# Expert rows weighted in the expert loop and added to the output by indirect accumulating writes, in place of a combine stage

**Profile.** One profiled execution on the slowest core, in us unless ns is written; L12 is line 12 of the kernel. 1 busy time (PEld: TensorE's weight loads), 2 busy tenths in 40 slices (PEclk: granted clock), 3 DMA queues, 4 the chain that ended last, 5 costly groups with the idle time before them and its releaser, 6 DMA issues. The chain is left out here.

```text
span 2347.1 us, 40949 instructions
## 1 busy us (share of the span) xinstructions
PE 1805.5 (77%) x9801; PEld 1315.1 (56%) x9802; DVE 1330.8 (57%) x2746; ACT 603.9 (26%) x1139; POOL 1257.8 (54%) x1220
## 2 busy tenths in 40 slices
PE   2770789889899999999997999997923999999200
PEld 1660455555555556565655777776612888878100
DVE  3788444444445555555556999996631444444354
ACT  0754111111111111111112222222612666656100
POOL 0221777777777777777773555554674111120575
PEclk9999999999999999999998999999965999999655
DMA  4305777777777777777773333332475666656687
GB/s 157 128 0 219 232 230 235 231 229 234 234 233 232 231 232 233 229 234 233 233 219 107 115 113 107 107 112 85 159 277 195 206 201 201 201 165 189 206 269 233
DMA packets 181010, 451.10 MB, mean 192 GB/s; under 512 B 24846, under 2 KB 25871, under 8 KB 180987
## 3 DMA queue, kind: packets, MB, share of 16 engines
q0 software_dynamic: 80128, 263.26, 37.7%
q1 hardware_dynamic: 80418, 149.13, 19.0%
q10 hardware_dynamic: 20440, 38.45, 4.4%
HBM read 339.11 MB, written 111.63 MB: 192 GB/s over the span
## 5 line engine op out<-in xcount | busy, mean ns | idle before, releaser
L1449 POOL DMA_INDIRECT gathered<-gather_table,src_now x784 | 756.4, 965 | 288.6 <-issue 274.9
L1483 PE MATMUL ps_sum<-gathered,one_hot 128*128 128x512 f16 x1952 | 458.6, 382 | 85.3 <-DMA gathered<-gather_table,src_now 44.9
L1569 DVE TENSOR_SCALAR one_hot<-iota,tile_start,dst_col 128x128 bf16 x976 | 247.8, 338 | 242.4 <-issue 242.3
L1483 PEld LDWEIGHTS ps_sum<-gathered,one_hot 128*128 x1952 | 175.7, 98 | 329.8 <-issue 147.1
L1557 DVE TENSOR_TENSOR acc<-acc,ps_sum x245 | 168.4, 687 | 245.7 <-PE ps_sum L1483 243.7
L138 PE MATMUL ps_qv<-w_qkv_thi,xn_tlo 128*128 128x512 f32 x392 | 172.2, 439 | 0.0
L138 PE MATMUL ps_qv<-w_qkv_thi,xn_thi 128*128 128x512 f32 x392 | 154.9, 395 | 0.0
L243 POOL TENSOR_TENSOR acc<-proj_t,g 128x512 f32 (+1 forms) x49 | 63.5, 1295 | 170.3 <-DVE g L361 170.3
L138 PE MATMUL ps_qv<-w_qkv_tlo,xn_thi 128*128 128x512 f32 x392 | 154.5, 394 | 0.0
L965 DVE TENSOR_TENSOR s_tlo<-s,s_thi 128x256 fp32r<-128x256 f32 x106 | 70.1, 665 | 132.6 <-ACT s_thi L929 132.6
L866 POOL DMA_INDIRECT chosen<-expert_rows,place_now x98 | 103.6, 1057 | 37.2 <-issue 19.2
(11 more groups left out here) (306 smaller groups left out, 4208.9 us busy)
## 6 DMA issues: line engine op xcount, KB each, us to landing
rows<-sorted_rows SPq DMA_DIRECT2D x55, 512.0 KB, 3.6
expert_rows<-y SPq DMA_DIRECT2D x53, 512.0 KB, 3.0
gathered<-gather_table,src_now POOLq DMA_INDIRECT x784, 3.8
q_rows<-q ACTq DMA_DIRECT2D x49, 256.0 KB, 3.8
proj_rows<-q_rows SPq DMA_DIRECT2D x49, 256.0 KB, 2.7
x_rows<-acc SPq DMA_DIRECT2D x49, 256.0 KB, 2.0
x_e<-x_rows SPq DMA_DIRECT2D x49, 256.0 KB, 3.2
x_rows_b<-in_x SPq DMA_DIRECT2D x48, 256.0 KB, 4.1
```

The source lines that it names most:

```text
L1449: pool.indirect_dma_start(ring[:, g, e, :, :].rearrange("p a d -> p (a d)"), None, table, bass.IndirectOffsetOnAxis(src_now[b][:, g * GE + ...
L1483: last = pe.matmul(ps_sum[:, half, :], one_hot[:, half, e, :], ring[:, g, e, part, :], start=e == 0 and part == 0, stop=e == GE - 1 and pa ...
L1569: last = dve.tensor_scalar(one_hot[:, half, e, :], iota[:, :], start, dst_col[:, bass.ds(at * GE + e, 1)], ALU.add, ALU.is_equal)
```

**Timings so far.**

- median time: 2346.09 us
- profiled execution: its own time: 2348.75 us
- profiled execution: span in the trace: 2347.1 us
- mean granted TensorE clock: 0.936 of full speed
- busy: TensorE, VectorE, ScalarE, GpSimd: 77%, 57%, 26%, 54%
- DRAM read, written: 339.11 MB, 111.63 MB

**Task.**

```python
xn = layernorm(x)                                  # 6250 x 512
top_logits, top_idx = top_k(xn @ Wg, 2)            # Wg 512 x 8
top_w = softmax(top_logits)
combine = sum(one_hot(top_idx, 8) * top_w[..., None], axis=-2)
out = 0
for e in range(8):
    h = silu(xn @ W1[e]) @ W2[e]                   # 512 x 256, 256 x 512
    out = out + combine[:, e:e + 1] * h
x = x + out
```

**Modification.** Each sorted row carries four more values: its row number, its best expert and the gap of its two logits (2064 bytes instead of 2048). `mix` stores `x2` straight into the output. In the expert loop ScalarE and VectorE work out each row's weight (a Tanh per pair) and apply it where `y` is copied from PSUM. `y` has four slots, two for experts with even numbers and two for odd ones, and GpSimd issues two indirect DMAs per pair that add the 256 rows to the output. It hands a slot on after the other slot of the same expert has landed; between experts it waits for everything. An expert with an odd number of pairs begins with one more slot turn, whose rows go to spare rows behind the output. The weights are split on ScalarE and VectorE in the first pair of each expert, ahead of the next one. The loads of `x2`, the store and gather of `expert_rows`, the combine stage and the last stores are gone. ScalarE's function table is loaded once, by hand, at the kernel's start.

```diff
+META = 4
+DW = D + META
+SLOTS = 4
+OUT_ROWS = NT * P + 4 * P + SLOTS * 2 * P
...
-                    sp.dma_start(x2_rows[bass.ds(t * P, P), :], acc[:, t, :]).then_inc(x2_stored, 16)
+                    sp.dma_start(out[bass.ds(t * P, P), :], acc[:, t, 0:D]).then_inc(x2_stored, 16)
...
+                    act.preload_act_table_set("silu_and_others")
...
             def _(pool):
...
+                def add_rows(slot, sets):
+                    for n in (0, 1):
+                        if sets is not None:
+                            pool.wait_ge(y_set[n], sets)
+                            settle(pool)
+                        pool.indirect_dma_start(out, bass.IndirectOffsetOnAxis(tokens[:, slot, n:n + 1], 0),
+                                                y[:, slot, n, :], None, compute_op=ALU.add).then_inc(y_added[slot], 16)
+
+                for slot in range(SLOTS):
+                    add_rows(slot, None)
+                    pool.reg_mov(landed[slot], 32)
+                for slot in range(SLOTS):
+                    pool.wait_ge(y_added[slot], 32)
+                pool.sem_inc(y_free, 2)
+
+                def use_slot(slot, other):
+                    sets = pool.snap(ready, min_val=1, max_val=PAIRS + 1)
+                    pool.wait_ge(tokens_set, sets + 1)
                     settle(pool)
...
+                    add_rows(slot, sets)
+                    pool.reg_add(landed[slot], landed[slot], 32)
+                    pool.reg_add(ready, sets, 1)
+                    all_landed(other)
+                    to_trash(other).then_inc(y_free, 1)
+
+                def expert(e, b):
+                    pool.reg_mov(ready, of_expert(pool, 3, e, 1, PAIRS + 1))
+                    with pool.Fori(0, of_expert(pool, 1, e, 1, PAIRS)):
+                        use_slot(2 * b, 2 * b + 1)
+                        use_slot(2 * b + 1, 2 * b)
+                    all_landed(2 * b + 1)
+                    to_trash(2 * b + 1)
...
             def _(act):
...
+                def pair(g, use, b, following=None):
+                    act.wait_ge(meta_copied, g + 1)
+                    act.wait_ge(weight_set, g + 1)
+                    act.activation(squashed[:, bass.ds(g % 2, 1), :].rearrange("p a n -> p (a n)"),
+                                   meta[:, bass.ds(g % 4, 1), :, 2].rearrange("p a n -> p (a n)"), ACT.Tanh,
+                                   scale=0.5).then_inc(squashed_set, 1)
                     for f in range(FC):
...
                     for n in (0, 1):
                         high_x(g + 1, n)
+                    if following is not None:
+                        high_weights(*following)
                     act.wait_ge(y_ready, 2 * g + 1)
-                    act.wait_ge(y_stored, 16 * g + 16)
-                    act.copy(y[:, 0, :], ps_y[0][:, :]).then_inc(y_set[0], 1)
...
+                    act.wait_ge(y_free, use + 2)
+                    act.wait_ge(weight_set, g + 2)
+                    act.activation(y[:, bass.ds(use % 2 + 2 * b, 1), 0, :].rearrange("p a d -> p (a d)"), ps_y[0][:, :], ACT.Copy,
+                                   scale=weight[:, 0:1]).then_inc(y_set[0], 1)
...
             def _(dve):
...
+                def pair(g, use, b, following=None):
+                    now = bass.ds(g % 4, 1)
+                    copy_meta(g + 1, bass.ds((g + 1) % 4, 1))
+                    dve.wait_ge(squashed_set, g + 1)
+                    dve.wait_ge(y_set[0], g + 1)
+                    dve.wait_ge(y_free, use + 2)
+                    dve.wait_ge(meta_copied, g + 1)
+                    dve.tensor_copy(tokens[:, bass.ds(use % 2 + 2 * b, 1), :], meta[:, now, :, 0]).then_inc(tokens_set, 1)
+                    dve.tensor_scalar(side[:, :], meta[:, now, :, 1].rearrange("p a n -> p (a n)"),
+                                      pair_mark[:, bass.ds(g, 1)], 0.5, ALU.is_equal, ALU.subtract).then_inc(weight_step, 1)
+                    dve.wait_ge(weight_step, 2 * g + 1)
+                    dve.tensor_tensor(side[:, :], side[:, :], squashed[:, bass.ds(g % 2, 1), :].rearrange("p a n -> p (a n)"),
+                                      ALU.mult).then_inc(weight_step, 1)
+                    dve.wait_ge(weight_step, 2 * g + 2)
+                    dve.tensor_scalar(weight[:, :], side[:, :], 0.5, None, ALU.add).then_inc(weight_set, 1)
                     for f in range(FC):
                         dve.wait_ge(s_hi_set, FC * g + f + 1)
                         dve.tensor_tensor(s_t[1][:, f, :], s[:, f, :], s_t[0][:, f, :].bitcast(F32), ALU.subtract
                                           ).then_inc(s_lo_set, 1)
                     for n in (0, 1):
                         low_x(g + 1, n)
+                    if following is not None:
+                        low_weights(*following)
...
```

More of the change, by code:

```diff
@@ L71 @@
 assert ET * P >= E and ER <= P and NT % 2 == 1 and GPT == 4 and EREST > 0 and NT % XPARTS == 0
-assert NT % CHUNK == 0 and CHUNK % 2 == 1 and REGION >= NT * P + 2 * P
+assert NT % CHUNK == 0 and CHUNK % 2 == 1 and REGION >= NT * P + 4 * P
 def node_tiles(eng, body):
@@ L405, in route @@
         picked_before = sb("picked_before", [P, NEXP], BF16)
[L406 to L409, removed]
+        place = sb("place", [P, NT, 2], I32)
         falling = sb("falling", [P, NEXP], F32)
@@ L643, in picks @@
                     these = bass.ds(k * CHUNK, CHUNK)
-                    dve.tensor_tensor(gap[:, these], best[:, :], next_best[:, :], ALU.subtract).then_inc(gap_set, 1)
-                    for to, one_hot in zip(all_picks, (first, second)):
-                        dve.tensor_copy(to[:, these, :], one_hot[:, :, :])
+                    dve.tensor_tensor(acc[:, these, D + 2], best[:, :], next_best[:, :], ALU.subtract).then_inc(gap_set, 1)
+                    dve.tensor_copy(acc[:, these, D + 1], best_no[:, :]).then_inc(mark_set, 1)
                     dve.wait_ge(picked_set, k + 1)
@@ L690, in _ @@
                 step(dve.tensor_copy(pairs[:, :], pairs_j[:, :]))
-                step(dve.tensor_scalar(pairs[:, :], pairs[:, :], 1.0, None, ALU.max))
+                step(dve.tensor_scalar(pairs[:, :], pairs[:, :], 2.0, None, ALU.max))
                 ends, reach, k = pairs, 1, 0
@@ L728, in _ @@
[L728 to L737, removed]
+                step(dve.tensor_copy(pair_row[:, :], pair_start[0:1, :]))
@@ new lines, in _ @@
+                step(dve.tensor_reduce(ends_passed[:, :], reached[:, :, :], AX_X, ALU.add))
+                step(dve.tensor_scalar(pair_mark[:, :], ends_passed[:, :], -1.0, float(NEXP), ALU.mult, ALU.add))
+                step(dve.tensor_scalar(pairs_i[:, :], pairs[:, :], 1.0, None, ALU.add))
+                step(dve.tensor_single_scalar(pairs_j[:, :], pairs_i[:, :], 1, ALU.arith_shift_right))
+                couples, odd, lead = (slice(n * NEXP + 1, (n + 1) * NEXP + 1) for n in (1, 2, 3))
@@ new lines, in _ @@
+                step(dve.tensor_copy(total[:, :], pairs_j[:, :]))
+                step(dve.tensor_copy(bounds[:, couples], total[0:1, :]))
+                step(dve.scalar_tensor_tensor(shift[:, :], total[:, :], 2.0, pairs[:, :], ALU.mult, ALU.subtract))
+                step(dve.tensor_copy(bounds[:, odd], shift[0:1, :]))
+                step(dve.tensor_tensor(total[:, :], starts[:, :], shift[:, :], ALU.subtract))
+                step(dve.tensor_scalar(bounds[:, lead], total[0:1, :], 2.0, None, ALU.add))
@@ L743, in experts @@
+    return bounds, pair_row, pair_mark, raw, raw_loaded
+def experts(nc, sb_in, ps_in, sem, turns, settle, ident, sorted_rows, bounds, pair_row, pair_mark, raw, raw_loaded,
+            w1, w2, out):
     scope = ExitStack()
@@ L748, in experts @@
                       for m, k, n in ((1, C, FF), (2, FC, D)))
-        rows = sb("rows", [P, 2, D], F32)
+        rows = sb("rows", [P, 2, DW], F32)
+        meta = sb("row_meta", [P, 4, 2, META], F32)
+        tokens = sb("row_tokens", [P, SLOTS, 2], I32)
+        squashed = sb("squashed_e", [P, 2, 2], F32)
+        side, weight = (sb(n, [P, 2], F32) for n in ("side_e", "weight_e"))
         x_t = [sb(f"x_t{m}", [P, C, 2 * P], F32R) for m in ("hi", "lo")]
@@ L752, in experts @@
         s_t = [sb(f"s_t{m}", [P, FC, 2 * P], F32R) for m in ("hi", "lo")]
[L753 to L756, removed]
+        y = sb("y", [P, SLOTS, 2, D], F32)
         ps_x = [ps(f"ps_x_e{n}", [P, 512]) for n in (0, 1)]
@@ L760, in experts, with pairs_of_expert, of_expert, skipped_slots @@
         ps_y = [ps(f"ps_y{n}", [P, 512]) for n in (0, 1)]
-        raw_loaded = [sem(f"raw_loaded{b}") for b in (0, 1)]
-        weights_split, weights_used, rows_loaded = sem("weights_split"), sem("weights_used"), sem("rows_loaded")
+        weights_hi_set, weights_lo_set = sem("weights_hi_set"), sem("weights_lo_set")
+        weights_used, rows_loaded = sem("weights_used"), sem("rows_loaded")
+        meta_copied, tokens_set, squashed_set = sem("meta_copied"), sem("tokens_set"), sem("squashed_set")
```

(180 more changed lines are left out.)

184 lines of the change are left out of this document (65 added, 119 removed).

**Estimate beforehand.** The prediction took the expert loop, with TensorE busy 364 of 384 us, and the combine stretch behind it to matter. It summed 2347 - 160 + 27 + 40 + 16 = 2270 us and forecast 2275 us, between 2220 and 2400.

**Effect.** New time over old: 0.9878, so faster.

The changed kernel takes 2317.43 us (median of 4 runs, 2315.38 to 2319.8) against 2346.24 us for the kernel before on the same chip: ratio 0.9878, 95% interval 0.986 to 0.9895, so 28.8 us faster. The profiled execution took 2319.8 us, its span is 2318.0 us.

The account below looks back on a forecast made before the run.

Parts of the forecast that it names:

- The combine stage goes, 160 us, all on the path: After the expert loop, TensorE idles from about 2187 to 2347 us during gather and combine; the change removes these 160 us.
- the cost of the first spare adds and the last landing: Around the expert loop, the first spare adds and the last landing were to cost some 16 us.
- Each pair gets 0.5 us longer, 27 us in all: In the expert loop, VectorE's low part of s waits for GpSimd's adds: about 0.5 us a pair, 27 us for 53.
- Five experts with an odd number of pairs at 8 us each, 40 us: At five odd experts, all adds must land and a spare turn be issued: about 8 us each, 40 us.
- The weight split moves from GpSimd, about even: The weight split moves from GpSimd to the two busier engines; about even, with no term in the sum.
- An add lands within a pair's time, 6 us estimated: In the expert loop, an adding pair of DMAs lands in an estimated 6 us, within the 6.60 us of a pair.
- The way to a slower kernel, landing in 10 us: Adds land in about 10 us, the loop grows by 180 us, kernel ends near 2440 us; chance of slower 0.22.

**Why the gain was less than half of the forecast.**

The prediction was 2275 us with the kernel faster by 71 us; it took 2317.43 us and is faster by 28.8. The direction and the range held, the size did not. The main cause: in the expert loop a ring of waits through four engines made an undisturbed pair of tiles take 8.79 us instead of 6.60, 115 us in all. With one wait and one small copy on VectorE moved behind the low parts of s and x, the ring was cut and the kernel took 2213.98 us instead of 2317.43.

- **The combine stage goes, 160 us, all on the path: right.** Behind the last VectorE copy of y there were 162 us and are now 7.9, and the cost of the first spare adds and the last landing, forecast at 16 us, is 9.5 + 7.9 = 17.4 us: TensorE's wait for the spare adds, and the stretch behind the last copy.
- **Each pair gets 0.5 us longer, 27 us in all: this step failed.** The mechanism was named: VectorE's low part of s waits for GpSimd's issues. The size was wrong: 2.2 us a pair, 115 us in 52 steps. The prediction let the second issue start the moment VectorE had copied its half of y, and counted 0.96 + 0.30 us for it. But the first issue stands in front of it: it started 0.80 us after ScalarE's copy ended and, being an add, took 1.56 + 0.30 us, so the second started at 2111.62 us, 1.29 us after VectorE's copy (which ended at 2110.33). From there to the low part of s it was 2.97 us where 2.76 were forecast. So that part came 4.26 us after the copy of y, not 2.74 as forecast nor 1.49 as before. Of the 2.77 us more than before, 0.71 was slack, since the product used to start 1.18 us after the low part of s did and now starts 0.47 after it; 2.06 us are left, and the weighted copy and its wait make up the 2.2. Cheaper issues alone did not heal it: with the adds made plain writes, issued in 0.96 us, the turn still took 7.72 us.
- **Five experts with an odd number of pairs at 8 us each, 40 us: the count was wrong.** 116 adds, less the 8 spare ones of the start, are 54 turns for 53 pairs, so one expert was odd. The step with its spare turn took 20.3 us, where the same step took 10.0 before; of the 10.3 more, 2.2 are the ring and 8 the spare turn.
- **The weight split moves from GpSimd, about even: a gain was overlooked.** At the six other changes of expert the kernel before took 25 us more than undisturbed pairs, the changed one 9 us more, 16 us less. In the kernel before VectorE's two low parts of s took 4.65 us while GpSimd split weights, against 0.43 us for one by the median. How much of the 16 us is the split was not tried by itself.
- **A lower clock: not in the sum.** In 22 of the remaining 39 pairs the granted clock was below 0.95, and they took 9.2 to 10.7 us; the 39 hold 21 us above 8.79 each. It fell in no such pair of the loop before. With plain writes, where TensorE's wait for the low part of s was 0.97 us instead of 2.05, nearly all these pairs ran at 1.00. That the shorter wait keeps the clock up was not tried by itself.
- **An add lands within a pair's time, 6 us estimated: right.** It lands in 4.9 us; GpSimd waited for a landing 8 times only. The way to a slower kernel, landing in 10 us, did not come. Adds are dear in DMA work all the same: with plain writes the loop's DMA work fell from 346 to 196 us. The Trainium skill, page "Collectives: The Full Stack", section "The bandwidth ceiling: the fold count and why AG ≠ RS ≠ AR", says that a reducing transfer is slow not for the addition but since it needs two source reads; the 7424 packets fewer with plain writes go the same way, though that page speaks of transfers between cores. The second read itself doesn't show here: the bytes read from HBM are 300.80 MB with the adds and with plain writes.
- **Ahead of the loop: not in the sum.** The changed kernel reached the loop 11.8 us earlier. The prediction put the hand-placed table load at nothing. Put alone into the kernel before, it gave 9.6 us (6 to 13). In the first stage of before, ScalarE shows 7 table loads of 1283 ns, 9.0 us. The Trainium skill, page "ScalarE: Activation LUTs", section "What ACT_TABLE_LOAD costs", gives about 1283 ns for the load, as here, and about 1380 ns for a drain with each switch; seven of both would be 18.6 us by that page, an estimate, and the measured gain is below it. In the trace the next activation starts 0.01 us behind each of the seven loads, so no drain shows there.

The forecast terms for the loop and its tail add up to 83 us and the measured ones to 115 + 8 - 16 + 21 + 9 + 8 = 145; with 162 removed and 12 gained ahead that is 29, the 29 of the spans. So the miss of the ring, 88 us, was partly hidden by luck: 32 us too much for the odd experts and 28 us of gains that were not in the sum (16 at the changes of expert, 12 ahead of the loop). In the kernel with the wait moved, the next limit is the load of the next rows. With the adds also made plain writes (so that the output lacks the sum), VectorE waited 36 instead of 75 us for them, and the kernel took 2174.82 us instead of 2213.98. Which part of an add slows those loads, its DMA time or the order in the queues, was not tried.

**What to carry to other kernels.**

When a hand-back of a buffer comes from another engine, follow it round until it meets itself, and add every start-to-start step in the order of each engine's program; a first DMA issue ahead of the second counts too. Place a wait just ahead of the instruction that needs what it guards: here the row numbers were wanted late, but their wait stood in front of work that TensorE was waiting for, and that cost 103 us. A stage that runs alone at the end can be folded into a loop at a gain only as far as the loop's order of work leaves room for it. And an undisturbed turn, read from one place of the timeline, is the shortest one: set it beside the mean over the whole loop (8.79 and 9.6 us here) before it is multiplied.

**What the runs showed of the hardware.**

- An indirect DMA from GpSimd that adds took 1.56 us to issue, a plain one of the same shape 0.96 us; landing took 4.9 us against 2.7 us.
- A two-column reset of the row numbers on GpSimd took 0.72 us right behind an adding issue and 0.14 us behind a plain one.
- GpSimd started its issue 0.80 us after ScalarE's copy that released it had ended.
- The granted clock in the loop was 0.90 where TensorE waited about 2 us in each pair, and 0.97 in the loops with shorter waits (before, wait moved, plain writes); the matmuls took 398.6 us instead of the 366.1 of the loop before.
- While GpSimd worked on 128x1024 values for 4.87 us, two VectorE subtractions of 128x256 took 4.65 us; one took 0.43 us by the median and 2.58 us at most.
- ScalarE loaded its table anew for each pair of the loop of before (53 times 1283 ns); without these loads the loop took 389.0 us, with them 386.2.
